# An LSTM's first matmuls read their inputs with a stride, where ScalarE had copied them into step order

**Profile.** How to read it: one execution, slowest core, us unless ns; L and a number is a source line. 1 busy time by engine, 2 the same in 40 slices (tenths; PEclk the granted TensorE clock), 3 DMA queues, 4 the chain that set the end, 5 groups by cost and what they waited for, 6 DMA issues and landing times.

```text
span 461.5 us, 8565 instructions; the slowest of 8 cores (452.6 to 461.5 us)
## 1 busy us (share of the span) xinstructions
PE 417.0 (90%) x2022; PEld 328.2 (71%) x2022; DVE 338.9 (73%) x850; ACT 314.1 (68%) x641; POOL 188.6 (41%) x188
## 2 busy tenths in 40 slices
PE   3777999999999977889899799999889998899997
PEld 2554767787888765767677578788668776677785
DVE  2788899797787646657665557888698876777884
ACT  1468878788658756787576474677656575399883
POOL 3254546464613212303413412562377465333463
PEclk9999999999999999999999998999999999799999
DMA  8951320032100590000200003352633200020601
GB/s 209 329 185 22 96 35 13 1 92 47 25 1 1 166 284 7 1 1 1 92 2 0 2 4 106 57 81 38 129 89 148 70 25 1 1 70 4 183 24 45
DMA packets 11120, 31.00 MB, mean 67 GB/s; under 512 B 1281, under 2 KB 1921, under 8 KB 9410
## 3 DMA queue, kind: packets, MB, share of 16 engines
q1 hardware_dynamic: 11074, 30.47, 24.6%
HBM read 29.81 MB, written 0.66 MB: 66 GB/s over the span
## 4 chain that ended last, share of the span: by engine, by line
PE 65%; DVE 12%; issue 7%; DMA 7%; ACT 6%; POOL 1%; DVEq 1%; SPq 0%; ACTq 0%; POOLq 0%
PE group_psum L1182 7%; PE group_psum L955 7%; PE group_psum L1183 7%; PE group_psum L1184 7%; PE group_psum L957 7%; PE group_psum L956 7%; PE group_psum L1425 3%; DMA small_high<-group_rows 2%; DMA x_all<-in_x 2%; DVE group_work L1109 2%; PE group_psum L1431 1%; PE group_psum L1442 1%; PE group_psum L2072 1%; DMA group_rows<-group_work 1%; PE group_psum L575 1%
## 5 line engine op out<-in xcount | busy, mean ns | idle before, releaser
L1139 POOL TENSOR_TENSOR group_hid_low<-group_work,group_hid_high 128x512 fp32r<-128x512 f32 x88 | 121.2, 1382 | 163.9 <-ACT group_hid_high L1122 163.8
L1122 ACT ACTIVATE group_hid_high<-group_work 128x512 fp32r<-128x512 f32 x176 | 106.5, 626 | 24.7 <-DVE group_work L1109 18.8
L1072 ACT ACTIVATE group_psum<-group_psum,constants 128x512 f32<-128x512 f32 x80 | 52.5, 657 | 35.0 <-PE group_psum L957 34.3
L955 PE MATMUL group_psum<-tokens_high,big_high 128*128 128x512 f32 x128 | 54.7, 427 | 5.0 <-DVE group_work L1106 2.1
L1182 PE MATMUL group_psum<-group_hid_high,big_high 128*128 128x512 f32 x128 | 52.3, 409 | 1.1 <-DVE group_hid_low L1137 1.0
L957 PE MATMUL group_psum<-tokens_high,big_low 128*128 128x512 f32 x128 | 50.9, 397 | 0.0
L956 PE MATMUL group_psum<-tokens_low,big_high 128*128 128x512 f32 x128 | 50.7, 396 | 0.0
L1183 PE MATMUL group_psum<-group_hid_low,big_high 128*128 128x512 f32 x128 | 50.4, 394 | 0.0
L1184 PE MATMUL group_psum<-group_hid_high,big_low 128*128 128x512 f32 x128 | 50.3, 393 | 0.0
L1137 DVE SCALAR_TENSOR_TENSOR group_hid_low<-group_work,group_hid_high 128x512 fp32r<-128x512 f32 x56 | 46.7, 836 | 1.9 <-ACT group_hid_high L1122 1.5
L955 PEld LDWEIGHTS group_psum<-tokens_high,big_high 128*128 128x128 f32 x128 | 24.2, 189 | 17.3 <-issue 12.6
(11 more groups left out here) (295 smaller groups left out, 945.5 us busy)
## 6 DMA issues: line engine op xcount, KB each, us to landing
big_raw<-in_experts SPq DMA_DIRECT2D x8, 1024.0 KB, 13.7
small_raw<-group_rows SPq DMA_DIRECT2D x27, 256.0 KB, 4.9
small_high<-group_rows SPq DMA_DIRECT2D x27, 256.0 KB, 4.7
mid_raw<-in_lstm SPq DMA_DIRECT2D x2, 1024.0 KB, 22.2
mid_raw<-in_experts SPq DMA_DIRECT2D x2, 1024.0 KB, 6.5
small_raw<-in_experts SPq DMA_DIRECT2D x1, 1024.0 KB, 5.9
constants<-in_constants SPq DMA_DIRECT2D x1, 972.5 KB, 8.1
x_all<-in_x SPq DMA_DIRECT2D x2, 256.0 KB, 5.9
```

The lines of the kernel that those rows point to most:

```text
L955: pe.matmul(bank, w.high[:, mix.first(k)], high_x, start=True, stop=False)
L1072: act.activation(mix.raw_hidden(k), mix.product(k), mix.layer.act, bias=mix.bias(k)).then_inc(mix.hid_ready, 1)
L1122: act.activation(mix.halves(k)[0], mix.hidden(k), ACT.Relu if mix.rectified[k] else ACT.Copy).then_inc(mix.high_ready, 1)
L1139: return engine.tensor_tensor(low, mix.hidden(k), high.bitcast(F32), ALU.subtract)
```

**Old kernel.**

| what | value |
|---|---|
| time, median of 3 runs | 463.1 us (460.56 to 465.22) |
| time of the profiled execution | 463.07 us |
| its span, slowest core (5) | 461.5 us |
| PE busy | 417.0 us, 90% of the span |
| DVE busy | 338.9 us, 73% |
| ACT busy | 314.1 us, 68% |
| POOL busy | 188.6 us, 41% |
| LSTM stretch, 122 to 217 us (95 us): PE, ACT, DVE busy | 85.54, 66.88, 63.80 us |
| the same stretch, granted TensorE clock | 1.00 |

**Computes.**

```python
h = relu(einsum('ts,bsh->bth', adj, x @ Wg0 + bg0))
h = relu(einsum('ts,bsh->bth', adj, h @ Wg1 + bg1))
for p in range(1, 5):                        # MAX_SKIP = 4
    nw = T // p                              # 128, 64, 42, 32 windows
    wins = h[:, :nw * p, :].reshape(B * nw, p, H)
    last = lstm_last(Wih[p-1], Whh[p-1], bih[p-1], bhh[p-1], wins)   # p steps
    idx = arange(nw) * p + (p - 1)
    h = h.at[:, idx, :].set(last.reshape(B, nw, H))
# a step: g = x_t @ Wih.T + h @ Whh.T + bias; i, f, gg, o = split(g)
#         c = sigmoid(f) * c + sigmoid(i) * tanh(gg); h = sigmoid(o) * tanh(c)
```

**Patch.** The four ScalarE copies of each LSTM with p over 1 are taken out, with the semaphore `placed`. The input products read `tokens_high` and `tokens_low` in place, by an access pattern with a stride of p elements, and wait for VectorE's writes of the tokens themselves. Every input product keeps its number and its columns. `PRODUCTS` changes from 73 filler matmuls in all to 65, and `TURNS`, the order of all ticks, is another one.

```diff
--- before.py
+++ after.py
@@ -1356,19 +1356,16 @@
         self.width = GB * (P // p)
         self.hidden = side.chip.tokens_high[g], side.chip.tokens_low[g]
         self.filled, self.taken = side.sem("lstm_gates_filled"), side.sem("lstm_gates_taken")
-        self.placed = side.sem("lstm_inputs_placed")
         self.step, self.tanh_ready = side.sem("lstm_step"), side.sem("lstm_tanh_ready")
         self.plain = p > 2
         self.steps = [count_of(side, "lstm_steps", (3 if s else 1) + (1 if self.plain and s < p - 1 else 3)) for s in range(p)]
         self.sets = [count_of(side, "lstm_sets", len(self.groups(s))) for s in range(p)]
         self.n = count_of(side, "lstm_units", p)
         self.end = side.counts["lstm_steps"]
-        self.places = count_of(side, "lstm_places", 4 if p > 1 else 0)
         self.done = (self.step, self.end)
 
         (self.values, self.cell, self.tanh, self.whole) = side.work[0:3], side.work[4], side.work[5], side.work[6]
         self.state = side.state
-        self.inputs = side.high[0:2] if p > 1 else self.hidden
 
     def groups(self, s):
 
@@ -1384,6 +1381,9 @@
         n = P // self.p
         by_step = self.hidden[half][:, :].rearrange("h (b t) -> h b t", t=P)[:, :, 0:self.p * n]
         return by_step.rearrange("h b (w s) -> h s b w", s=self.p)[:, first:last]
+
+    def inputs(self, half, first, last):
+        return self.windows(half, first, last) if self.p > 1 else self.hidden[half][:, :]
 
     def by_window(self, ap):
         return ap.rearrange("h (b w) -> h b w", b=GB)
@@ -1423,13 +1423,13 @@
         for j in gates:
             for w_half in range(2):
                 pe.matmul(self.bank(j, first, last), self.weight(0, w_half, j),
-                          self.inputs[0][:, first * self.width:last * self.width], start=False, stop=False,
+                          self.inputs(0, first, last), start=False, stop=False,
                           skip_group_check=True)
 
     def low_products(self, pe, gates, first, last):
         for j in gates:
             mm = pe.matmul(self.bank(j, first, last), self.weight(0, 0, j),
-                           self.inputs[1][:, first * self.width:last * self.width], start=False, stop=(first == 0),
+                           self.inputs(1, first, last), start=False, stop=(first == 0),
                            skip_group_check=True)
         return mm
 
@@ -1481,17 +1481,16 @@
                 pe.wait_ge(self.step, self.steps[0] - 1)
                 self.add_biases(pe, (self.O,))
             if self.p > 1:
-                pe.wait_ge(self.placed, self.places + 1)
+                pe.wait_ge(self.step, self.steps[0] - 2)
             for gates in self.groups(0):
                 self.high_products(pe, gates, 0, 1)
             if self.p > 1:
-                pe.wait_ge(self.placed, self.places + 3)
+                pe.wait_ge(self.step, self.steps[0])
             for gates in self.groups(0):
                 self.low_products(pe, gates, 0, 1).then_inc(self.filled, 1)
         if part == 0 and s:
             self.from_state(pe, s)
         if part == 2 and s == 0 and self.p > 1:
-            pe.wait_ge(self.placed, self.places + 4)
             for gates, n in (((self.F,), None), ((self.G, self.I), 0), ((self.O,), 1)):
 
                 if n is not None:
@@ -1501,14 +1500,6 @@
 
     def act(self, act, t):
         s, part = divmod(t, self.UNIT)
-        if t == 0 and self.p > 1:
-            high, end = self.end_before() - 2, self.end_before()
-            for half, ready in enumerate((high, end)):
-                act.wait_ge(self.step, ready)
-                for first, last in ((0, 1), (1, self.p)):
-                    cols = self.inputs[half][:, first * self.width:last * self.width]
-                    act.activation(cols.rearrange("h (s b w) -> h s b w", s=last - first, b=GB),
-                                   self.windows(half, first, last).bitcast(F32), ACT.Copy).then_inc(self.placed, 1)
         if part == 1:
             for n, gates in enumerate(self.groups(s)):
                 self.wait_set(act, self.filled, s, n)
@@ -1528,10 +1519,6 @@
         if part == 3:
             act.wait_ge(self.step, self.steps[s] + (3 if s else 1))
             act.activation(self.cols(self.tanh), self.cols(self.cell), ACT.Tanh, scale=0.5).then_inc(self.tanh_ready, 1)
-
-    def end_before(self):
-
-        return self.steps[0]
 
     def dve(self, dve, t):
         s, part = divmod(t, self.UNIT)
@@ -2080,26 +2067,26 @@
 LETTERS = "ABCDEFGHIJKLMNOPQRSTUVWXYZabcdefghijklmnopqrstuvwxyz0123456789!#$%&()*+,-./:;<=>?@[]^_`{|}~"
 
 
-PRODUCTS = (22, 5, 6, 4, 13, 8, 8, 7)
-
-
-TURNS = ("[A[^>A>A^A`II>ABAIA^I>_B^IA^AAIA^IAIAIIIA^>>>^IIA>^AAB>IA>AA>_^>>^__>_>]>BA`>>A>_A>>>_^AA>AAA_QAOA`Q"
...
+PRODUCTS = (23, 5, 8, 5, 8, 5, 7, 4)
+
+
+TURNS = ("[A[^A^AA>IBIA>I>^B`AI^^AIAA>^IAIAI_AIAA^IB^AA^IIAI>AI^A_>A_^>>>>]>>_>_A>A`>_>A>^_>A>_>A>B_>>AQAAA^QA"
...
 
 
 class Row:
```

More of the change, by code:

```diff
@@ new lines @@
+PRODUCTS = (23, 5, 8, 5, 8, 5, 7, 4)
+TURNS = ("[A[^A^AA>IBIA>I>^B`AI^^AIAA>^IAIAI_AIAA^IB^AA^IIAI>AI^A_>A_^>>>>]>>_>_A>A`>_>A>^_>A>_>A>B_>>AQAAA^QA"
+         "A]`OOAR>Q`_BAQB_OPNOMNBNLRMQN_B{QOKLBNKNM{MMQ]QLMNKO_MQLKBNQLRKMBNLONRMLKQ{QMNOKNLKLMQMBQNORLKMKNQLR"
+         "QNKLQBLM{ONLKKMLBQMNKOM]B_KBNLRQQMLBNQKONBMLLKNMBQOKNQ_MKBLQKLMNROQNBKQNQMBLLMBOKB_NKMNBLQOBMBQ_BZZB"
+         "KXMLNXBQLLNMKONLKMBZBQZaLQ{XBX`KMYLONNZMLaWMLWZWKVXWVUVKWKKUKJaaTJUWZJ`TVCWVUZVUXTT{CZUaWTVVWCUZUXTC"
+         "WZVTCZWUCXWVTCZZVCWTUTaVXWZCVUC{ZXTVWUTZUTVC{UWVZCWTZ`VXCU{UWZCUCWVTVTXCUUZWCVUTWCVTCZTaXWZVCZUWZCXT"
+         "CCCWCaVZVTU`CWUCXVZWVTWUTCZCXWZCUVCUUVTCWCZCVXTWCCVZUUTZCCCTWXVWTVTUUCCTUCTT`CCSSCSDCDCDC?CDCC`|CDDC"
+         "@DC{?`?CDD?CD?DDC@CCCDDC{DCC?@CCD>CDCDDDDC>C{CD>DDD>>CC>D>>>CDCDDDCDCCiDCDDgDCD}{iiDCDCDCgDihD{giDDf"
+         "gD}DehDfDgdDh}DDfeDDehDfcdheD}fDDDiDdgeiDdhcDgfhDcdicDfeDDghefeDcd?cdD?cdD@c??bDDD}Dbb>?@>EEE>>D>>DD"
+         ">>DEqDDEqD?DEEoEDqDDo}EpEoqnEmpqnEmplolEnkmplnqEoEmqpok}nokmlEpEqnmoElplEnkmEkpElnk}kEmlEEEEkjEjjEEF"
+         "FF@EEEEF?FE?>??FFE?E}E?EFEEEEEEFyyEFwywEy}FExFzzwvzyuvFtwuxvzyuFwsvtFvuzsFuyvuFt~}zyFtvuwsFsytvuFstF"
+         "vutyFFy}FwzsvuywFsFFvvuuFttysFywsttvuvuFytyssFwFFFvuvustyt}zFy@zvsszwttuysvFutyzwFFv~vsyFFztFsvyz7s}"
+         "wF7F5Fyuuutvt575FFsty7sFvw~u75vu6yu44s7v63z}23t8y4583244zy28sw}v3143t71u81472y821w3tsv2715ty47u31vs4"
+         "2uts354774ys132715v324t3wu387}88412v1y8u252t743t8yus7w~~s534317vstuv24281u72s3145t4231731247ts2534s1"
+         "7r2r43r887113725r1248r437r513742r1751472331r2447r125G>314377G22G`1415324873247GGG13~5~2~314GG2GG1132"
+         "1G0>0>G>>0GGG0000GG)0)0?H?HG?H>GGG?HG>HGHGHHH&&G)HHH&)&*>())H*&%%$#$*#&H(%%$?!HH%#!%)$#HH!&)H<H*$#$H"
+         "!&%<H%#:)!H&H%=!$H:)<#);$=<:#//!&<*;=:.=&<:.:%!--//.,)//.<<&-,%)$%,:)#:*$/-~=<.&-%=/.,:.#!&/,..=<-$)"
+         "*-:!%$)<#-!,$/#:!&<$#:-./#&%-,./-,<,:/.<,-:!.%$!/-#.$<<:,:#/.,/!,--.!,,-,999+++",)
```

**Forecast.** TensorE was taken to bound the LSTM stretch from 122 to 217 us. From 463.1 us, 3.5 us gained and 2 us added for strided reads gave about 461.5 us, between 455.5 and 470 us.

**After the run.** Run time went up by 1.8%.

The changed kernel took 471.4 us where the kernel before took 463.1 us (medians): the ratio is 1.0183, 95% interval 1.0144 to 1.0223. It is slower, by some 8 us. The profiled execution's span was 469.8 us on core 6, the slowest.

What follows compares the result with a forecast made beforehand.

Steps and rivals of the forecast that it cites:

- Which engine binds: LSTM stretch, 122 to 217 us: TensorE, busy 85.54 of 95 us, bounds it; only 9.5 us of gaps can be won.
- the price of the stride: Input matmuls' strided reads on TensorE: half rate on the 24 of 384 columns costs 4 us, counted as 2 us.
- Short matmuls hide it: Input matmuls of 128 columns start 0.11 us apart, twice what their columns need, so half rate adds nothing there.
- The gain: Removing 24 ScalarE copies (11.4 us) between the experts' matmuls: 2.0 us of TensorE waits plus 1.5 us moving up, 3.5 us.
- The new order at nothing: Order of ticks and eight fewer filler matmuls: no effect on the time, give or take 2 us.
- The named way to slower: TensorE's strided reads at ScalarE's 1.84 ns a column: 13 us over 24 matmuls of 384 columns, about 472 us.

**Why the prediction was wrong.**

About 461.5 us was predicted, between 455.5 and 470 us, for a kernel before of 463.1 us; 471.4 us was measured.

**The main cause.** The input matmuls of the LSTMs read their moving operand at half the rate once its elements are not neighbours: 256 columns went from 0.118 to 0.228 us, 336 from 0.155 to 0.31 us, 384 from 0.174 to 0.348 us. Over the 126 input matmuls of p = 2, 3 and 4 that is 13.4 us by the typical spacings, and TensorE's busy time grew by 12.2 us in the LSTM stretch, where the engine was already busy for nine tenths of the time. With only the reads made packed again (same new order, no copies) the kernel took 461.9 us in place of 471.4 us, and the LSTM stretch 92.4 us in place of 102.4 us.

**Which engine binds: right.** TensorE was said to bound the stretch from 122 to 217 us and its 9.5 us of gaps to be all that could be won. The stretch did lengthen with TensorE's work: between packed and strided reads, in the new order, 11.3 us more of it made 10.0 us more time, and only the remainder filled gaps.

**The term that failed: the price of the stride.** The sum counted 2 us for it: half of 4 us, for half the rate on the 24 matmuls of 384 columns alone. The 4 us for those was right (24 x 0.174 = 4.2 us measured). Two things were wrong. First, steps of 8 bytes were taken as free, since ScalarE's copies of p = 2 showed no price, and those of 12 bytes were left out of the sum without a reason. On TensorE 8 and 12 bytes cost as much per column as 16, and these matmuls, of 256, 168 and 336 columns, brought 9.1 of the 13.4 us. ScalarE's rows don't tell the price of a read on TensorE. They even differ among themselves, in the kernel before (the figures behind the bar: busy us, mean ns of one; L1530 reads packed columns, L1510 elements 8, 12 and 16 bytes apart):

```profile
L1530 ACT ACTIVATE group_work<-group_work 128x256 f32<-128x256 f32 x4 | 1.7, 415 | 0.3
L1510 ACT ACTIVATE group_hid_high<-tokens_high 128x256 fp32r<-128x256 f32 x4 | 1.5, 426 | 1.0 <-DVE tokens_high L1569 1.0
L1510 ACT ACTIVATE group_hid_high<-tokens_high 128x168 fp32r<-128x168 f32 x2 | 0.8, 424 | 0.9 <-DVE tokens_high L1569 0.9
L1510 ACT ACTIVATE group_hid_high<-tokens_high 128x336 fp32r<-128x336 f32 x2 | 1.3, 656 | 0.0
L1510 ACT ACTIVATE group_hid_high<-tokens_high 128x128 fp32r<-128x128 f32 x2 | 0.8, 424 | 0.1
L1510 ACT ACTIVATE group_hid_high<-tokens_high 128x384 fp32r<-128x384 f32 x2 | 1.8, 885 | 0.0
```

From 168 to 336 columns 12 bytes apart took 1.4 ns a column and from 128 to 384 columns 16 bytes apart 1.8 ns, while 256 columns 8 bytes apart took about as long as packed ones.

Second, the term was halved for doubt, which makes a time that neither outcome has: either a 384-column matmul costs 0.17 us or 0.35 us.

The Trainium skill ("SBUF — State Buffer", the note on cachelines) says that consecutive accesses to the same 16-byte line "hit full bandwidth", and that at least two are needed in each line. These runs don't agree for TensorE's moving operand in fp32r: elements 8 bytes apart (two in each 16 bytes) and pairs of neighbours both ran at about half the rate, 0.228 us for 256 columns against 0.118 us packed. The measurement decides.

**Short matmuls hide it: right for 128 columns.** Matmuls of 128 columns were said to be spaced by something else than their columns already, and went from 0.112 to 0.118 us only. Those of 168 columns did not hide it whole: 0.11 to 0.157 us.

**The gain was over-counted too.** 3.5 us were expected from taking out 11.4 us of ScalarE copies: 2.0 us of waits seen in the trace, and 1.5 us of what moves up behind them. In the old order, with packed reads and the copies gone, the ratio to the kernel before was 0.9970 (0.9929 to 1.0011), 1.4 us and not clear of nothing. Part of the reason is that TensorE then waited 0.8 + 0.5 us for VectorE's writes of the tokens themselves, behind which the copies had stood. In the new order it was 3.4 us, as TensorE waits longer for copies there (3.2 us). Both changes together, without the stride, gave a ratio of 0.9948 (0.9904 to 0.9992), 2.4 us.

**The new order at nothing: right.** With the copies kept and only the order and filler counts changed the kernel took 465.8 us beside 465.1 us for the kernel before, ratio 1.0022 (0.9985 to 1.0060). It is right for the whole and not for its parts: the LSTM stretch took 95.3 us in this kernel and 93.1 us before.

**The named way to slower**, in which TensorE's strided reads are as slow as ScalarE's, gave the right time, about 472 us, by luck. Its sum was 1.84 ns a column, ScalarE's price at a stride of 16 bytes, on the 24 matmuls of 384 columns. TensorE took 0.91 ns a column, half of that, but the other strides paid it as well: the 24 brought 4.2 us and not 13, and the other 102 brought 9.2 us.

The account, in ratios to the kernel before: 0.9948 for order and copies, times 1.0183 / 0.9948 = 1.0236 for the stride (some 11 us; 9 us in the old order), is the 1.0183 measured.

**What to carry to other kernels.**

A copy on an engine with time to spare can be what keeps the bound engine at full rate: before folding a rearrangement into a matmul's moving operand, compare the copy's waits on the critical engine (here 2.0 us) with the columns that would be read at half the rate (here 13.4 us more). Take the price of an access pattern from the engine that will read it, or count it as unknown with both outcomes in the range; another engine's rows don't stand in for it. A pattern of many dimensions is harmless as long as its innermost runs are long: runs of 32, 42 and 64 neighbours kept nearly the full rate.

**What the runs showed of the hardware.**

TensorE's fp32r matmuls of 256, 336 and 384 columns took 0.45 to 0.46 ns for each moving column of packed data and 0.89 to 0.92 ns when the elements stood 8, 12 or 16 bytes apart, about the same at all three. Pairs of neighbours, 16 or 32 bytes from pair to pair, cost as much as lone elements (0.228 us for 256 columns, 0.348 us for 384). Runs of 42 and of 32 neighbours cost slightly more than copies in one piece: 0.163 against 0.155 us for 336 columns, 0.178 against 0.174 us for 384. A matmul of 128 columns hid the lower rate almost wholly, at 0.118 us against 0.112 us.

ScalarE behaves otherwise: its copies of 256 elements 8 bytes apart showed next to no price (426 ns, beside 415 ns for an activation of 256 packed columns), those from elements 12 bytes apart took 424 ns for 168 columns and 656 ns for 336, and those from elements 16 bytes apart 424 ns for 128 columns and 885 ns for 384 (means).
